# A four-layer graph-attention kernel with new static orders on all five engines and new PSUM banks

**Profile.** One profiled execution on the slowest core, in us unless ns is written; L12 is line 12 of the kernel. 1 busy time (PEld: TensorE's weight loads), 2 busy tenths in 40 slices (PEclk: granted clock), 3 DMA queues, 4 the chain that ended last, 5 costly groups with the idle time before them and its releaser, 6 DMA issues. The chain is left out here.

```text
span 205.9 us, 5647 instructions; the slowest of 8 cores (202.5 to 205.9 us)
## 1 busy us (share of the span) xinstructions
PE 190.4 (92%) x1770; PEld 172.7 (84%) x1770; DVE 162.9 (79%) x646; ACT 145.5 (71%) x521; POOL 43.4 (21%) x49
## 2 busy tenths in 40 slices
...
GB/s 131 257 272 200 129 95 12 0 0 3 131 103 0 2 3 2 3 76 3 3 123 9 0 81 0 3 2 53 3 0 0 5 5 51 0 3 53 2 0 105
...
## 3 DMA queue, kind: packets, MB, share of 16 engines
...
...
## 5 line engine op out<-in xcount | busy, mean ns | idle before, releaser
L745 ACT ACTIVATE te_sb<-te_sb,nmax 128x128 f32<-128x128 f32 x128 | 49.6, 391 | 0.8 <-DVE nmax L1044 0.8
L1044 DVE CUSTOM_DVE_ANT_0 te_sb<-ps,pair_bias_sb 128x128 f32<-128x128 f32 x128 | 28.8, 285 | 5.2 <-PE ps L557 4.9
L692 ACT ACTIVATE e_sb<-leaky_sb,nmax 128x128 f32<-128x128 f32 x48 | 18.7, 393 | 9.5 <-DVE nmax L929 6.7
L745 ACT ACTIVATION_READ_ACCUMULATOR te_sb<-te_sb,nmax 128x1 f32 x128 | 24.4, 190 | 0.0
L678 ACT ACTIVATE xhi<-ps 128x512 fp32r<-128x512 f32 x24 | 14.3, 595 | 9.4 <-PE ps L464 9.3
L568 PE MATMUL ps<-table,te_sb 128*128 128x128 f32 x128 | 17.7, 276 | 2.7 <-ACT te_sb L745 1.9
L861 DVE TENSOR_TENSOR xlo<-ps,xhi 128x512 fp32r<-128x512 f32 x24 | 16.4, 684 | 2.3 <-ACT xhi L678 2.1
L533 PE MATMUL ps<-fp_sb,pt_sb 128*128 128x256 f32 x64 | 16.9, 389 | 1.4 <-ACT pt_sb L702 1.3
L568 PEld LDWEIGHTS ps<-table,te_sb 128*128 128x128 f32 x128 | 14.3, 140 | 4.3 <-ACT te_sb L745 3.8
L725 ACT ACTIVATE ptm_sb<-ps 128x512 f32<-128x512 f32 x32 | 17.1, 597 | 0.7 <-PE ps L568 0.7
L1169 POOL TENSOR_TENSOR rstd_sb<-veps_sb,minus_half 128x2 f32<-128x2 f32 x8 | 7.1, 885 | 44.3 <-DVE veps_sb L1007 44.3
...
## 6 DMA issues: line engine op xcount, KB each, us to landing
...
```

Source lines behind the costliest of these rows:

```text
L692: last = act.activation(at(e[n], pair)[:, g, :], at(lk[n], pair)[:, g, :], ACT.Exp, bias=at(nmax[n], pair)[:, g:g + 1], accum_out=at(rsum[ ...
L745: last = act.activation(at(te2, pair)[:, j, c, g, :], at(te2, pair)[:, j, c, g, :], ACT.Exp, scale=-1.0, bias=at(nmax2, pair)[:, j, c, g:g ...
L1044: last = dve.tensor_tensor_reduce(at(te2, pair)[:, j, c, g, :], bank_of(f"sc{j}", pair)[:, (c * G + g) * P:(c * G + g + 1) * P], at(pair_b ...
```

**Timings so far.**

| what | value |
|---|---|
| time, median of 3 runs | 209.31 us (208.1 to 209.33) |
| span of the profiled execution, slowest core | 205.9 us (cores 202.5 to 205.9) |
| granted TensorE clock, by core | 0.980 to 0.999 |
| TensorE busy | 190.4 us, 92%, 1770 matmuls |
| VectorE busy | 162.9 us, 79% |
| ScalarE busy | 145.5 us, 71% |
| GpSimd busy | 43.4 us, 21% |

**Reference program.**

```python
def layer0_and_3(x, adj, W, b, wq, wk):       # layer 0 and layer 3 (other weights)
    fp = x @ W + b
    logits = fp @ wq + swap(fp @ wk) + (1 - adj) * -1e9
    a = softmax(leaky_relu(logits, 0.01))
    return a @ fp + x

def layer1(x, adj, ...):
    s = (x @ Wq + bq) @ swap(x @ Wk + bk) / 16
    a = where(adj == 0, 0, softmax(where(adj == 0, -1e18, s)))
    return layernorm(x + (a @ x) @ Wc) * gamma + beta

def layer2(x, adj, ...):                       # 8 heads of 32
    s = Q_h @ swap(K_h) / sqrt(32) + a[:, None] + c[None, :] + b_g + log(adj + 1e-9)
    return concat_h(softmax(s) @ V_h) + x

x = layer0(x); x = layer1(x); x = layer2(x); x = layer3(x)
```

**Modification.** The order strings of SyncE, TensorE, ScalarE, VectorE and GpSimd are replaced, and so is the table of PSUM banks. No operation, size, ring, semaphore or wait rule is changed; who waits for whom on a bank follows from the new order and the new table. The orders come from a replay of the durations of a trace.

At the end of TensorE's order, `sc:7` stood behind `p3:5`, `kb3:5`, `pt3:4` and `pv3:4` and stands ahead of them now, and ahead of `pt2_0:6`; `pt3:5` and `pv3:5` have moved behind `pv2:7`. At the end of ScalarE's, `hi3:5` stands behind `kt2c:7`, `exp3:5` and `pt3c:5` behind `exp2:7`, where `exp3:4` and `pt3c:4` are now ahead of it. At the end of VectorE's, `x3:6` stands ahead of `rinv2:7`. At the start, the broadcasts of the bias rows `sr1` and `sr2` come ahead of the first projection `p0:0`, and `sp3` comes later.

```diff
 SYNC_ORDER = """
-adj:2 xt:3 xt:4 xt:5 x:2 adj:3 xt:6 x:3 adj:4 x:4 x:5 xt:7 x:6 adj:5 y:0 y:1 x:7 adj:6 y:2 adj:7 y:3 y:4 y:5 y:6 y:7
+xt:3 xt:4 x:2 adj:2 adj:3 x:3 xt:5 x:4 xt:6 adj:4 xt:7 adj:5 x:5 x:6 y:0 x:7 adj:6 y:1 adj:7 y:2 y:3 y:4 y:5 y:6 y:7
 """
 
 TENSOR_ORDER = """
-warm:0 sp0:0 p0:0 cst:0 sr0:0 p0:1 kb0:0 cst1:0 kb0:1 sr1:0 pt0:0 comb:0 pv0:0 p0:2 xt1:0 pt0:1 sr2:0 sp3:0 kb0:2
-pv0:1 tt1:0 xc1:0 s1:0 p0:3 pt0:2 xt1:1 kb0:3 pt1:0 pv0:2 pv1:0 tt1:1 xc1:1 xt1:2 pt0:3 s1:1 p0:4 tt1:2 pt1:1 pv0:3
...
-pt2_2:2 kb3:1 xt2:3 pv0:4 kb0:5 pv2:2 kt2:3 ot2:2 v2:3 qt2:3 pt0:5 xt1:4 cb2:3 xt3:2 sc:3 pt3:1 tt1:4 pv0:5 xc1:4
-pv3:1 p3:2 s1:4 xt1:5 kb3:2 pt2_3:3 p0:7 pt1:4 pt2_2:3 pt2_1:3 pv1:4 pt2_0:3 pt3:2 xc1:5 kb0:6 pv2:3 tt1:5 ot2:3
-pv3:2 pt0:6 s1:5 xt3:3 pv0:6 kb0:7 xt2:4 p3:3 xt1:6 pt1:5 kb3:3 qt2:4 pv1:5 v2:4 pt3:3 kt2:4 cb2:4 tt1:6 sc:4 pt0:7
-xc1:6 s1:6 xt2:5 pv0:7 pv3:3 kt2:5 xt1:7 v2:5 qt2:5 cb2:5 pt2_2:4 pt2_3:4 pt2_1:4 pt1:6 sc:5 pt2_0:4 pv1:6 pv2:4
-tt1:7 ot2:4 xc1:7 s1:7 pt2_0:5 xt3:4 pt2_2:5 pt2_3:5 pt2_1:5 xt2:6 pt1:7 p3:4 pv1:7 kb3:4 qt2:6 v2:6 pv2:5 kt2:6
-ot2:5 pt3:4 cb2:6 xt2:7 sc:6 xt3:5 pv3:4 qt2:7 v2:7 p3:5 kt2:7 cb2:7 kb3:5 pt2_2:6 pt2_1:6 pt2_0:6 sc:7 pt2_3:6
-pv2:6 pt2_1:7 pt3:5 ot2:6 pv3:5 pt2_0:7 pt2_3:7 pt2_2:7 xt3:6 pv2:7 ot2:7 p3:6 xt3:7 kb3:6 p3:7 kb3:7 pt3:6 pv3:6
-pt3:7 pv3:7
+warm:0 sp0:0 sr1:0 sr2:0 cst:0 p0:0 sr0:0 kb0:0 p0:1 comb:0 pt0:0 kb0:1 cst1:0 pv0:0 p0:2 xt1:0 pt0:1 p0:3 kb0:2 pv0:1
+tt1:0 kb0:3 xt1:1 xc1:0 s1:0 tt1:1 xc1:1 pt1:0 pt0:2 s1:1 pv1:0 pv0:2 p0:4 pt0:3 pt1:1 xt1:2 sp3:0 pv1:1 pv0:3 tt1:2
...
+xt2:3 kb3:0 pt2_0:1 pt2_3:1 kb0:4 sc:2 pv2:1 v2:3 ot2:1 pt0:4 kt2:3 pt3:0 pv0:4 xt3:1 qt2:3 xt1:4 cb2:3 pv3:0 p3:1
+kb0:5 pt2_2:2 kb3:1 tt1:4 xc1:4 s1:4 p0:6 sc:3 pt0:5 pt2_1:2 pt2_0:2 pt2_3:2 pv0:5 pt3:1 pt1:4 pv2:2 pv1:4 xt1:5 p0:7
+ot2:2 tt1:5 xc1:5 xt3:2 s1:5 pt2_3:3 pt2_1:3 pv3:1 p3:2 pt1:5 xt2:4 kb3:2 pt2_0:3 kb0:6 pv1:5 pt2_2:3 v2:4 pv2:3 kt2:4
+pt3:2 ot2:3 pt0:6 qt2:4 pv0:6 xt3:3 cb2:4 sc:4 xt1:6 xt2:5 p3:3 tt1:6 kb3:3 xc1:6 kb0:7 pv3:2 s1:6 v2:5 qt2:5 pt0:7
+cb2:5 kt2:5 pt1:6 pv0:7 pv1:6 pt2_3:4 xt1:7 pt2_2:4 pt2_1:4 sc:5 pt2_0:4 tt1:7 xc1:7 xt2:6 pv2:4 s1:7 v2:6 ot2:4
+pt2_0:5 pt1:7 qt2:6 cb2:6 pv1:7 kt2:6 pt2_1:5 pt2_2:5 pt2_3:5 sc:6 pt3:3 xt3:4 xt2:7 pv3:3 pv2:5 p3:4 qt2:7 kb3:4 v2:7
+ot2:5 pt2_3:6 kt2:7 cb2:7 xt3:5 pt2_2:6 pt2_1:6 sc:7 pt2_0:6 pt3:4 pv3:4 pv2:6 p3:5 kb3:5 pt2_2:7 ot2:6 pt2_1:7
+pt2_3:7 pt2_0:7 xt3:6 pv2:7 pt3:5 ot2:7 pv3:5 p3:6 xt3:7 kb3:6 p3:7 pt3:6 kb3:7 pv3:6 pt3:7 pv3:7
 """
 
 SCALAR_ORDER = """
-log:0 w0hi:0 sr0c:0 hi0:2 exp0:0 chi:0 pt0c:0 mhi:0 exp0:1 sr1c:0 hi1:0 pt0c:1 sr2c:0 log:1 hi0:3 tt1c:0 exp0:2
-whi1:0 xc1c:0 hi0:4 exp1:0 pt0c:2 hi1:1 pt1c:0 whi3:0 tt1c:1 exp0:3 hi1:2 pt0c:3 xc1c:1 exp1:1 whi2:0 whi0:0 pt1c:1
...
-qt2c:3 pt0c:5 hi1:4 pt3c:1 hi3:2 exp2_2:3 tt1c:4 exp2_1:3 xc1c:4 exp2_3:3 exp2_0:3 exp1:4 hi1:5 pt1c:4 exp3:2
-pt2_3c:3 pt2_1c:3 pt2_2c:3 pt2_0c:3 ot2c:3 pt3c:2 exp0:6 tt1c:5 log:5 pt0c:6 hi3:3 xc1c:5 hi2:4 exp1:5 pt1c:5 hi1:6
-qt2c:4 exp3:3 pt3c:3 kt2c:4 exp0:7 tt1c:6 pt0c:7 log:6 exp2_2:4 xc1c:6 hi2:5 exp2_1:4 exp2_0:4 kt2c:5 hi1:7 exp2_3:4
-exp1:6 qt2c:5 pt2_3c:4 pt1c:6 pt2_2c:4 pt2_1c:4 pt2_0c:4 exp2_3:5 ot2c:4 exp2_2:5 tt1c:7 exp2_0:5 exp2_1:5 hi3:4
-exp1:7 xc1c:7 hi2:6 pt1c:7 pt2_0c:5 pt2_1c:5 pt2_3c:5 pt2_2c:5 exp3:4 qt2c:6 ot2c:5 kt2c:6 pt3c:4 hi2:7 log:7 hi3:5
-exp2_1:6 exp2_2:6 qt2c:7 exp2_3:6 exp2_0:6 kt2c:7 pt2_2c:6 pt2_1c:6 pt2_0c:6 exp3:5 pt2_3c:6 exp2_1:7 ot2c:6
-exp2_0:7 pt3c:5 exp2_3:7 pt2_1c:7 exp2_2:7 pt2_0c:7 pt2_3c:7 pt2_2c:7 hi3:6 ot2c:7 hi3:7 exp3:6 pt3c:6 exp3:7 pt3c:7
+sr1c:0 w0hi:0 hi0:2 log:0 sr0c:0 exp0:0 pt0c:0 sr2c:0 mhi:0 hi0:3 log:1 exp0:1 chi:0 pt0c:1 hi1:0 whi1:0 whi2:0 hi0:4
+tt1c:0 hi1:1 exp0:2 hi0:5 xc1c:0 exp1:0 tt1c:1 pt1c:0 pt0c:2 xc1c:1 exp1:1 exp0:3 pt0c:3 pt1c:1 hi1:2 whi0:0 hi2:0
...
+pt2_1c:2 pt2_0c:2 pt2_3c:2 pt3c:1 pt1c:4 exp2_2:3 ot2c:2 hi1:5 exp2_3:3 exp2_1:3 tt1c:5 xc1c:5 hi3:2 exp2_0:3 exp1:5
+pt2_3c:3 log:5 pt2_1c:3 pt1c:5 hi2:4 pt2_0c:3 pt2_2c:3 exp3:2 ot2c:3 exp0:6 pt0c:6 kt2c:4 pt3c:2 qt2c:4 hi3:3 hi1:6
+hi2:5 exp2_3:4 tt1c:6 log:6 exp2_0:4 xc1c:6 exp2_2:4 exp0:7 exp1:6 exp2_1:4 pt0c:7 pt1c:6 kt2c:5 qt2c:5 pt2_3c:4 hi1:7
+pt2_2c:4 pt2_1c:4 log:7 exp3:3 pt2_0c:4 exp2_3:5 tt1c:7 hi2:6 exp2_0:5 ot2c:4 xc1c:7 exp1:7 exp2_1:5 pt1c:7 exp2_2:5
+pt2_0c:5 qt2c:6 kt2c:6 pt2_1c:5 pt2_2c:5 pt2_3c:5 pt3c:3 hi3:4 hi2:7 exp2_3:6 exp2_2:6 ot2c:5 exp2_1:6 exp2_0:6 qt2c:7
+pt2_3c:6 kt2c:7 hi3:5 pt2_2c:6 exp3:4 pt2_1c:6 pt2_0c:6 pt3c:4 exp2_1:7 exp2_2:7 ot2c:6 exp2_3:7 exp2_0:7 pt2_1c:7
+pt2_3c:7 pt2_2c:7 pt2_0c:7 hi3:6 exp3:5 ot2c:7 pt3c:5 hi3:7 exp3:6 pt3c:6 exp3:7 pt3c:7
 """
 
 VECTOR_ORDER = """
-ones:0 cols0:0 consts:0 qk0:0 p0c:0 z0:0 max0:0 qk0:1 w0lo:0 cols1:0 z0:1 p0c:1 rinv0:0 clo:0 max0:1 x1:0 consts2:0
-qk0:2 mlo:0 p0c:2 lo1:0 rinv0:1 cols3:0 z0:2 max0:2 row1:0 x1:1 z1:0 max1:0 qk0:3 rinv1:0 z0:3 lo1:1 max0:3 p0c:3
...
-lo1:6 max3:3 z0:7 sum1:5 stats1:5 ac2:4 max0:7 v2c:4 mean1:5 bias2:4 rinv3:3 gam1:5 sc2:4 x2:5 row1:6 sc1:4 rinv0:7
-sc0:4 lo2:5 z1:6 x1:7 y:3 sc3:4 ac2:5 v2c:5 max1:6 bias2:5 lo1:7 rinv2:4 rinv1:6 sc3:5 sc2:5 sc0:5 sum1:6 sc1:5
-stats1:6 o2:4 mean1:6 x3:4 row1:7 z1:7 max1:7 gam1:6 x2:6 lo3:4 rinv1:7 rinv2:5 lo2:6 qk3:4 p3c:4 sum1:7 z3:4
-stats1:7 max3:4 mean1:7 ac2:6 gam1:7 v2c:6 x2:7 rinv3:4 o2:5 x3:5 bias2:6 sc1:6 lo2:7 sc2:6 lo3:5 sc3:6 sc0:6 ac2:7
-v2c:7 y:4 qk3:5 p3c:5 z3:5 max3:5 bias2:7 rinv2:6 sc1:7 sc0:7 rinv3:5 sc2:7 sc3:7 o2:6 rinv2:7 x3:6 y:5 lo3:6 o2:7
-x3:7 qk3:6 p3c:6 lo3:7 z3:6 max3:6 qk3:7 z3:7 max3:7 p3c:7 rinv3:6 rinv3:7 y:6 y:7
+ones:0 cols0:0 consts:0 qk0:0 consts2:0 z0:0 max0:0 p0c:0 qk0:1 w0lo:0 p0c:1 z0:1 max0:1 cols1:0 rinv0:0 x1:0 qk0:2
+p0c:2 mlo:0 lo1:0 rinv0:1 clo:0 qk0:3 x1:1 p0c:3 z0:2 max0:2 z0:3 lo1:1 row1:0 rinv0:2 z1:0 max1:0 max0:3 row1:1
...
+x2:5 x1:6 bias2:4 lo3:3 sc3:4 lo1:6 sc0:4 qk3:3 lo2:5 sc1:4 z3:3 sc2:4 z0:7 row1:6 y:2 max0:7 z1:6 max1:6 ac2:5 p3c:3
+v2c:5 max3:3 bias2:5 rinv0:7 rinv1:6 x1:7 sum1:6 stats1:6 rinv2:4 lo1:7 mean1:6 sc3:5 gam1:6 x2:6 rinv3:3 sc0:5 sc1:5
+row1:7 lo2:6 z1:7 max1:7 ac2:6 v2c:6 o2:4 sc2:5 rinv1:7 x3:4 bias2:6 sum1:7 stats1:7 mean1:7 gam1:7 x2:7 sc1:6 sc3:6
+lo3:4 sc2:6 lo2:7 y:3 qk3:4 rinv2:5 p3c:4 sc0:6 z3:4 max3:4 o2:5 x3:5 ac2:7 v2c:7 bias2:7 rinv3:4 sc1:7 sc2:7 lo3:5
+y:4 sc3:7 sc0:7 qk3:5 z3:5 rinv2:6 p3c:5 o2:6 x3:6 max3:5 lo3:6 rinv2:7 rinv3:5 o2:7 y:5 x3:7 qk3:6 z3:6 lo3:7 max3:6
+qk3:7 p3c:6 z3:7 rinv3:6 max3:7 y:6 rinv3:7 p3c:7 y:7
 """
 
 GPSIMD_ORDER = """
-neg0:0 neg1:0 fills:0 neg0:1 lo0:2 neg0:2 neg1:1 full1:0 lo0:3 scale2q:0 wlo1:0 neg0:3 lo0:4 wlo3:0 neg1:2 full1:1
-rstd1:0 full1:2 wlo0:0 wlo2:0 rstd1:1 rstd1:2 full1:3 lo0:5 neg1:3 lo0:6 neg0:4 rstd1:3 neg0:5 full1:4 neg1:4 neg1:5
-lo0:7 neg0:6 full1:5 rstd1:4 neg0:7 full1:6 neg1:6 rstd1:5 full1:7 neg1:7 rstd1:6 rstd1:7
+fills:0 neg0:0 lo0:2 neg0:1 neg1:0 neg1:1 lo0:3 neg0:2 neg0:3 full1:0 scale2q:0 full1:1 wlo2:0 lo0:4 wlo1:0 rstd1:0
+full1:2 wlo0:0 neg1:2 neg1:3 full1:3 rstd1:1 lo0:5 rstd1:2 neg1:4 wlo3:0 rstd1:3 neg0:4 lo0:6 neg1:5 full1:4 neg0:5
+neg1:6 lo0:7 full1:5 rstd1:4 neg0:6 neg1:7 rstd1:5 full1:6 neg0:7 rstd1:6 full1:7 rstd1:7
 """
 
 BANKS = {
-    "p0": (5, 1, 6, 0, 0, 4, 0, 2),
-    "kb0": (3, 7, 0, 4, 0, 2, 4, 7),
-    "sc0": (5, 4, 5, 0, 0, 3, 2, 2),
-    "p3": (1, 2, 3, 4, 0, 4, 6, 5),
...
+    "p0": (0, 4, 0, 4, 4, 1, 2, 4),
+    "kb0": (7, 0, 7, 6, 7, 4, 7, 5),
+    "sc0": (2, 1, 5, 6, 7, 3, 1, 6),
+    "p3": (1, 6, 6, 1, 6, 0, 6, 3),
...
 }
```

More of the change, by code:

```diff
@@ L72 @@
-xt2:0 pv1:1 xc1:2 qt2:0 xt1:3 s1:2 v2:0 kt2:0 cb2:0 xt2:1 pt1:2 sc:0 pv1:2 v2:1 xc1:3 pt2_1:0 tt1:3 cb2:1 qt2:1
-kt2:1 pt2_3:0 pt2_0:0 pt2_2:0 xt2:2 sc:1 pv2:0 s1:3 ot2:0 v2:2 xt3:0 qt2:2 cb2:2 kt2:2 p3:0 pt2_1:1 pt2_3:1 kb3:0
-pt2_2:1 pt2_0:1 sc:2 pt1:3 kb0:4 pv2:1 pv1:3 ot2:1 pt3:0 pt2_1:2 pv3:0 xt3:1 p0:5 pt2_0:2 p3:1 p0:6 pt0:4 pt2_3:2
-pt2_2:2 kb3:1 xt2:3 pv0:4 kb0:5 pv2:2 kt2:3 ot2:2 v2:3 qt2:3 pt0:5 xt1:4 cb2:3 xt3:2 sc:3 pt3:1 tt1:4 pv0:5 xc1:4
-pv3:1 p3:2 s1:4 xt1:5 kb3:2 pt2_3:3 p0:7 pt1:4 pt2_2:3 pt2_1:3 pv1:4 pt2_0:3 pt3:2 xc1:5 kb0:6 pv2:3 tt1:5 ot2:3
@@ L82 @@
-pt3:7 pv3:7
+warm:0 sp0:0 sr1:0 sr2:0 cst:0 p0:0 sr0:0 kb0:0 p0:1 comb:0 pt0:0 kb0:1 cst1:0 pv0:0 p0:2 xt1:0 pt0:1 p0:3 kb0:2 pv0:1
+tt1:0 kb0:3 xt1:1 xc1:0 s1:0 tt1:1 xc1:1 pt1:0 pt0:2 s1:1 pv1:0 pv0:2 p0:4 pt0:3 pt1:1 xt1:2 sp3:0 pv1:1 pv0:3 tt1:2
+xt2:0 xc1:2 xt1:3 s1:2 qt2:0 kt2:0 v2:0 pt1:2 xc1:3 cb2:0 xt2:1 sc:0 tt1:3 pv1:2 v2:1 s1:3 p0:5 pt2_2:0 kt2:1 cb2:1
+pt1:3 pt2_0:0 qt2:1 pv1:3 pt2_1:0 pt2_3:0 xt2:2 sc:1 pv2:0 kt2:2 ot2:0 v2:2 xt3:0 qt2:2 pt2_1:1 cb2:2 p3:0 pt2_2:1
+xt2:3 kb3:0 pt2_0:1 pt2_3:1 kb0:4 sc:2 pv2:1 v2:3 ot2:1 pt0:4 kt2:3 pt3:0 pv0:4 xt3:1 qt2:3 xt1:4 cb2:3 pv3:0 p3:1
@@ L83 @@
+ot2:5 pt2_3:6 kt2:7 cb2:7 xt3:5 pt2_2:6 pt2_1:6 sc:7 pt2_0:6 pt3:4 pv3:4 pv2:6 p3:5 kb3:5 pt2_2:7 ot2:6 pt2_1:7
+pt2_3:7 pt2_0:7 xt3:6 pv2:7 pt3:5 ot2:7 pv3:5 p3:6 xt3:7 kb3:6 p3:7 pt3:6 kb3:7 pv3:6 pt3:7 pv3:7
 """
 SCALAR_ORDER = """
-log:0 w0hi:0 sr0c:0 hi0:2 exp0:0 chi:0 pt0c:0 mhi:0 exp0:1 sr1c:0 hi1:0 pt0c:1 sr2c:0 log:1 hi0:3 tt1c:0 exp0:2
```

(17 more changed lines are left out.)

28 lines of the change are left out of this document (17 added, 11 removed), and 52 rows, old and new, of the table BANKS.

**Predicted.** TensorE was taken to set the pace up to about 160 us, then the last pair's chain to decide the end. 209.3 us less a 4.7 us lead plus 2.0 us lengthening gave 206.6 us, range 203.4 to 210.2.

**Effect.** Change in run time: -0.83%.

The changed kernel takes 207.14 us (median of 20 runs), the kernel before 208.82 us (20 runs). The ratio is 0.9917, with a 95% interval of 0.9897 to 0.9937: faster by 0.8%, or 1.7 us. In some executions one die runs at a lower granted clock and takes several per cent longer; they are left out of all ratios and of the times of the experiments, and where the profile is of such a one, only cores 4 to 7, the other die, are read. The profiled execution took 206.24 us, its slowest core (core 1) spans 204.4 us, and the others lie between 199.8 and 204.3 us.

What follows compares the result with a forecast made beforehand.

Steps and rivals of the forecast that it cites:

- lead of 4.7 us: End of the kernel: the last pair's scores start 4.7 us sooner, because TensorE work moves from ahead of them to behind.
- if the stretch before stays dense: Stretch ahead of the last pair's scores: if it stays dense, the scores begin near 171 us.
- four or five small waits: Rival, dense part: orders fit one replay too closely; four or five new waits of 0.5 to 1 us give 211 us.
- About a microsecond: Up to about 160 us, where TensorE sets the pace: new orders and banks win about a microsecond, can lose as much.
- lengthening of 2.0 us: Behind the last pair's scores: the path to the end grows by 2.0 us, taking back part of the lead.
- lengthening terms named: Behind the scores: high-part copy (about 0.6 us), VectorE work, weighted sum (1.15) with transposes; residual sum (0.70) done earlier.

**Why the prediction came near the time, and missed its main step.**

The forecast was 206.6 us, in a range of 203.4 to 210.2, with a chance of 0.52 for a gain of over 1% and 0.30 for a time within 1%. It was the sum of 209.3 us, a lead of 4.7 us for the last pair's scores, and 2.0 us given back behind them. Measured were 207.14 us, a gain of 0.83%. The time lay in the range, and that is in part luck: the gain is the difference of a larger gain and a loss that the forecast did not see, and the larger gain has another make-up than the sum gave it.

**The main cause of the measured outcome.** The new orders win about 5 us, and a wait in their new start, with the clock that falls behind it, loses 3 to 4 of them. With a single step of ScalarE moved, the copy of pair 2's high part from ahead of the first exponentials to behind them, the kernel took 203.7 and 204.0 us (ratio to before 0.9736), where the change as made took 207.1 (0.9917). On the slowest core that copy waits for a load until 14.9 us; the exponentials' inputs are ready at 12.9; TensorE stood 2.46 us for them, 0.77 us more behind them, and its granted clock then fell to 0.50 for some 5 us. On seven of the eight cores TensorE stood 0.8 to 2.5 us for these exponentials and its clock fell. They start the last pair's scores between 171.1 and 174.9 us, the eighth, without that wait and at full clock, at 169.97. The mean granted clock of the cores is 0.974 over 18 executions of the changed kernel, and 0.987 over 15 of the kernel before.

**The condition "if the stretch before stays dense" is the step that failed.** It meant that TensorE loses no time ahead of the last pair's scores. The prediction looked for lost time as four or five small waits spread over the dense part, as a rival, and left the start out of the sum. Yet the diff moves steps there: on the slowest core of each kernel the maxima that the exponentials need became ready 1.7 us sooner (12.9 against 14.6 us), while the load that ScalarE's order has ahead of the exponentials landed in the same span of time as before (12.8 to 14.9 us over the cores, before 13.0 to 14.3). A static order can use an earlier input only as far as every step ahead of it has its own. The Trainium skill says in "Trainium Architecture — The Big Picture", under "What this means for kernel authors", that the engines are independent processors, and that an operation on one does not block an operation on another unless a semaphore is put between them. The trace agrees: while ScalarE stood 6.45 us for the load, TensorE went on until it came to its own wait for the exponentials, and stood 2.46 us there. Within ScalarE's own order the wait for the load held three steps that did not need it.

**The fallen clock is the larger part of that loss.** With eight matmuls that compute nothing put into the gap, and the wait left as it was, the kernel took 204.8 us (ratio 0.9771): 2.3 of 3.2 us came back. On core 7 the granted clock from 20 to 25 us was 1.00 instead of 0.50, and 40 matmuls ran there instead of 20. On that core the last pair's scores start 2.6 us sooner for it (170.62 against 173.24 us). The Trainium skill ("TensorE: Matmul & The Clock Gate", Terms) prices time at a lowered clock as that time times the share of pulses held back. By that page's rule the 5 us at 0.50 cost core 7 an estimated 2.5 us, and with the 5 us at 0.83 ahead of them an estimated 3.35 us. The measured 2.6 us agree roughly and lie below the second figure; part of the time at a lowered clock is time in which TensorE has other waits. With the copy moved, six cores still had a shorter fall (0.75 to 0.91 over two stretches of 5 us), and their scores start within 0.5 us of those of the two cores at full clock.

**The lead of 4.7 us was near in size by luck: the work moved is 2.9 us.** With the start mended, the scores come 4.8 us sooner than before (170.0 against 174.9 us, medians of the cores). Counted as moved behind the scores were a projection (2.58 us), a weighted sum (1.15), two short steps (0.24 each) and four transposes of one head group (0.47). The transposes net to nothing: the change moves the group `pt2_0:6` behind the scores, but `pt2_3:6` ahead of them, so 20 matmuls moved and not 24. The projection was priced from the row of pair 6's, behind 185 us, where the granted clock was 0.50 (core 2, 190.5 to 193.1 us). The one that moved stands ahead of the scores at a clock of 1.00 and takes 1.45 us there (170.65 to 172.10), the weighted sum 1.03, the short steps 0.22 each: 2.9 us. The rest of the measured lead was not in the sum. On core 3, at full clock in both kernels, the scores start 4.4 us sooner, and TensorE is busy ahead of them for 4.7 us less (stretch from 0 to the scores, before and after; first TensorE's busy time):

```profile
0.00:174.35 174.35, 169.54 (x1593) 156.57 (x1593) 147.18 (x583) 130.29 (x464) 43.53 (x49) 1.00 0.18 52
0.00:169.97 169.97, 164.85 (x1572) 155.47 (x1572) 144.77 (x575) 129.00 (x459) 43.52 (x49) 1.00 0.18 52
```

2.9 us of that are the moved work, and about 1.8 us are the same matmuls standing closer together. With the old end put back behind the same start and middle, the scores come 6.4 us later (176.4 against 170.0 us): 2.9 us of work, about 2.7 us of new waits, and the rest matmuls less close. With the new end behind the old start and middle the kernel gained only 0.4% (0.9921 to 1.0004); the scores came 1.4 us sooner, and 2.1 us on the four cores at full clock, which is the 2.9 us less 0.8 us of new waits. The prediction took the lead for a matter of the end alone. Measured, it needs the end and the middle together: each alone gave 0.9963 and 1.0024, both together 0.9736, where the two mixed kernels carry waits at their seams.

**"About a microsecond" to win or lose in the dense part was too small, and stood in the sum at nothing.** New orders up to 140 us with the old end gained nothing (1.0024). Yet of the 1.8 us by which the matmuls stand closer on core 3, two groups hold 0.9: ahead of the last pair's scores the same 32 matmuls of layer 1's weighted sums take 6.67 us in the changed kernel and 7.17 us before, and the 64 of layer 1's scores 6.86 and 7.28 us (worked out from the starts in the timeline, less the idle time that it shows). Both kernels book this time as busy. A TensorE that reads 98% busy could still be packed closer; why these matmuls stand closer was not tested.

**The lengthening of 2.0 us was too large.** By the medians of the cores the way behind the scores grew by 1.5 us (28.5 to 30.0). At the like clock (0.90 from 190 us on) the way from the last pair's scores to the end takes 29.2 us with the new order and the copy moved, and 28.2 us before. The lengthening terms named were the right ones: pair 5's exponentials (0.90 us) and its weighted sum (0.88 us) now lie on the chain, and the earlier residual sum and the earlier projection of pair 6 pay part of it back. That earlier projection was not in the forecast. Cores at a lower clock from 190 us on need about 2 us more, in both kernels (31.5 us at 0.74 with the copy moved, 30.4 us at 0.81 before).

**The errors offset each other.** With the start mended the orders gain 5.2 us (209.0 to 203.9), not the 2.7 us forecast, and the start takes 3.2 us off. What is left lies 0.5 us beside the forecast. Inside the lead it is the same: 1.8 us too much for the work moved stood against about 2 us of closer matmuls that were not counted. Of the 5.2 us the profiled executions show 4.0 (scores 4.8 us sooner, 0.9 us longer behind them, medians); the rest is that the profiled execution of before was a short one.

Two questions stay open. What the new start costs by itself was tried with the old order behind it and took 217.4 us, but most of that arose behind the seam of the two orders. And how much of the gain each of the five orders holds, or the banks, was not tried apart.
